# A gated recurrence on eight cores: two products with a blended weight in place of three with split weights, for five steps

## The edit

For steps 14 to 16 and the propagations after steps 12 and 16, a sum is two products, `w_hi v_hi + w_blend v_low`. With e = 1/64, `w_blend` is `w_hi + 65 w_lo` in f16 and `v_low` is `(1 + e) v - v_hi`; the sum is then (1 + e) times the wanted one, up to small terms, and so the seeds are scaled by 1 + e and the functions by its inverse. The four blended weights stand in the memory of `y` and of one slot of the ring. VectorE makes each in two halves, a scaling (`raise_low`) and a sum (`blend`), spread from before step 1 to step 13. The second product of a group comes later in TensorE's order, with other groups between. Nine squares in place of eight stand in steps 17 to 25, and one peak fewer is sought, two of them before step 1.

```diff
-SQUARE_STEPS = [14, 15, 16, 18, 19, 20, 22, 23]
+SQUARE_STEPS = [17, 18, 19, 20, 21, 22, 23, 24, 25]
-PEAK_STEPS = [1, 2, 3, 13, 14, 15, 17, 18, 19, 21, 22, 23]
+EARLY_PEAKS = 2
+PEAK_STEPS = [12, 13, 17, 18, 19, 21, 22, 23, 24]
+BLEND_SHIFT = 2.0 ** 6
+BLEND = 1.0 + 1.0 / BLEND_SHIFT
+BLENDED = [(H_BLOCK + g, half) for g in (*GATES, PR) for half in range(2)]
+RAISED_AT, BLENDED_AT = {0: [6, 7], 1: [0, 3], 2: [1, 4], 3: [2, 5]}, {1: [0], 2: [1], 3: [2], 4: [6], 5: [3], 9: [7], 13: [4, 5]}
...
+        y_blends, ring_blends = blends_in(y[:].rearrange("p t k c -> p (t k c)")), blends_in(ring[:, 0, :])
+        w_blend = {P_BLOCK: y_blends[:, 0], H_BLOCK + R: y_blends[:, 1], H_BLOCK + Z: ring_blends[:, 0], H_BLOCK + C: ring_blends[:, 1]}
...
-                nc.scalar.activation(dst[:], own_sums[g], func, scale=1.0 / SUM_SCALE).then_inc(own_done[g], 1)
+                nc.scalar.activation(dst[:], own_sums[g], func, scale=1.0 / (SUM_SCALE * scale_of(blends(n)))).then_inc(own_done[g], 1)
...
                         past_gate(C, past_cand, ACT.Tanh, n - 1)
+                        if n in SQUARE_STEPS:
+                            square(SQUARE_STEPS.index(n))
...
+            def raise_low(i):
+                b, half = BLENDED[i]
+                some = slice(half * HALF, (half + 1) * HALF)
+                dve.wait_ge(w_lo_ready, lows_to(b) - 1 + half)
+                nc.vector.tensor_scalar(w_blend[b][:, some], w_lo[:, b, some], BLEND_SHIFT + 1.0, None, ALU.mult).then_inc(w_raised, 1)
+            def blend(i):
+                b, half = BLENDED[i]
+                some = slice(half * HALF, (half + 1) * HALF)
+                dve.wait_ge(w_raised, raised_to(i))
+                nc.vector.tensor_tensor(w_blend[b][:, some], w_blend[b][:, some], w_hi[:, b, some], ALU.add).then_inc(w_blended, 1)
...
+            def low_part(low, whole, high, blended):
+                if blended:
+                    return nc.vector.scalar_tensor_tensor(low[:], whole[:], BLEND, high[:], ALU.mult, ALU.subtract)
+                return nc.vector.tensor_tensor(low[:], whole[:], high[:], ALU.subtract)
...
             split_w(R, 1)
+            peak(0)
             keep(11)
+            peak(1)
...
             keep(13)
+            for i in RAISED_AT[0]:
+                raise_low(i)
...
                     keep_state(n)
                     if n > 1:
+                        for i in BLENDED_AT.get(n, ()):
+                            blend(i)
                         past_pass_state(n)
...
                 if n < LAST:
                     past_reset(n)
+                for i in RAISED_AT.get(n, ()):
+                    raise_low(i)
+                if not after_prop(n) or n == 1:
+                    for i in BLENDED_AT.get(n, ()):
+                        blend(i)
...
+            def part_product(dst, weights, v):
+                for m in range(KT):
+                    for k in range(KT):
+                        last = product(dst[:, m, :], weights[:, k, m * P:(m + 1) * P], v[:, k, :])
+                return last
...
                 if after_prop(n):
                     if n > 1:
                         own_pass(n - 1)
+                        if pass_blends(n - 1):
+                            fill(n, R)
+                        own_pass_blend(n - 1)
                         past_candidate(n - 1)
-                    fill(n, R)
+                    if not pass_blends(n - 1):
+                        fill(n, R)
                     fill(n, Z)
...
                     own_gate(n, R)
-                    past_candidate(n - 1)
-                    own_gate(n, Z)
+                    if blends(n):
+                        own_gate(n, Z)
+                        own_gate_blend(n, R)
+                        past_candidate(n - 1)
+                        own_gate_blend(n, Z)
+                    else:
+                        past_candidate(n - 1)
+                        own_gate(n, Z)
                     fill(n, R)
...
                     own_candidate(n)
                     fill(n, Z)
+                    if blends(n):
+                        own_candidate_blend(n)
                 past_gate(n, R)
```

More of the change, by code:

```diff
@@ L46 @@
 assert OWN_WARM % PROP == 1 and PAST_WARM % PROP == 1 and STEPS % PROP == 1
-FULL_FROM, PASS_FULL_FROM = 14, 12
-assert FULL_FROM % PROP == 2 and PASS_FULL_FROM % PROP == 0 and PASS_FULL_FROM < FULL_FROM
+FULL_FROM, PASS_FULL_FROM, THREE_FROM = 14, 12, 17
+assert FULL_FROM % PROP == 2 and PASS_FULL_FROM % PROP == 0 and PASS_FULL_FROM < FULL_FROM and THREE_FROM % PROP == 1
+BLEND_SHIFT = 2.0 ** 6
+BLEND = 1.0 + 1.0 / BLEND_SHIFT
 QUADS = STEPS // PROP + 1
@@ L110 @@
 HALVED = range(PAST_LEN + 1, LAST)
-PEAK_STEPS = [1, 2, 3, 13, 14, 15, 17, 18, 19, 21, 22, 23]
+EARLY_PEAKS = 2
+PEAK_STEPS = [12, 13, 17, 18, 19, 21, 22, 23, 24]
 PAST_PEAKS = [17, 18, 19, 22]
-assert len(PEAK_STEPS) == PEAKS - 1 and len(PAST_PEAKS) == PAST_PIECES
+BLENDED = [(H_BLOCK + g, half) for g in (*GATES, PR) for half in range(2)]
+assert P_BLOCK == H_BLOCK + PR
+RAISED_AT, BLENDED_AT = {0: [6, 7], 1: [0, 3], 2: [1, 4], 3: [2, 5]}, {1: [0], 2: [1], 3: [2], 4: [6], 5: [3], 9: [7], 13: [4, 5]}
+assert len(PEAK_STEPS) + EARLY_PEAKS == PEAKS - 1 and len(PAST_PEAKS) == PAST_PIECES
 SPLIT_AHEAD = 2
@@ L176, in gru_kernel, with blends_in @@
         y_part = sb("y_part", [P, KT, CHUNKS])
+        def blends_in(store):
+            return store.bitcast(F16).rearrange("p (b k n) -> p b k n", b=2, k=KT)
+        y_blends, ring_blends = blends_in(y[:].rearrange("p t k c -> p (t k c)")), blends_in(ring[:, 0, :])
+        w_blend = {P_BLOCK: y_blends[:, 0], H_BLOCK + R: y_blends[:, 1], H_BLOCK + Z: ring_blends[:, 0], H_BLOCK + C: ring_blends[:, 1]}
         peaks, squares, ranges = sb("peaks", [P, PEAKS]), sb("squares", [P, SQUARES]), sb("ranges", [P, RANGES])
@@ L214, in gru_kernel @@
         peak_ready, square_ready, low_flags_ready, lows_counted = [sem(n) for n in ("peak_ready", "square_ready", "low_flags_ready", "lows_counted")]
+        w_raised, w_blended = sem("w_raised"), sem("w_blended")
         bias_ready, begin_ready = sem("bias_ready"), sem("begin_ready")
@@ L253, in step_lows, with blends, blends_after, pass_blends @@
             return n + 1 >= FULL_FROM or n % PROP == 0 and n >= PASS_FULL_FROM
+        def blends(n):
+            return FULL_FROM <= n < THREE_FROM
+        def blends_after(n):
+            return pass_blends(n) if n % PROP == 0 else blends(n + 1)
+        def pass_blends(n):
+            return PASS_FULL_FROM <= n < THREE_FROM
+        def raised_to(i):
+            return [j for n in sorted(RAISED_AT) for j in RAISED_AT[n]].index(i) + 1
+        def blended_to(g):
+            return [BLENDED[i] for n in sorted(BLENDED_AT) for i in BLENDED_AT[n]].index((H_BLOCK + g, 1)) + 1
+        def scale_of(blended):
+            return BLEND if blended else 1.0
         def lows_after(n):
@@ L497, in seed_pass @@
                 dst = p_sums(q, j)
-                nc.scalar.activation(dst, bias_seed[:, PR].unsqueeze(2).to_broadcast(list(dst.shape)), ACT.Copy).then_inc(p_seeded[j], 1)
+                scale = scale_of(j == 0 and pass_blends(q * PROP))
+                nc.scalar.activation(dst, bias_seed[:, PR].unsqueeze(2).to_broadcast(list(dst.shape)), ACT.Copy, scale=scale).then_inc(p_seeded[j], 1)
             def passed(j, dst, summed, done, q):
                 act.wait_ge(summed[PR], q + 1)
-                nc.scalar.activation(dst[:], p_sums(q, j), ACT.Tanh, scale=1.0 / SUM_SCALE).then_inc(done[PR], 1)
+                scale = scale_of(j == 0 and pass_blends(q * PROP))
+                nc.scalar.activation(dst[:], p_sums(q, j), ACT.Tanh, scale=1.0 / (SUM_SCALE * scale)).then_inc(done[PR], 1)
             def own_passed(q):
@@ L533, in seed @@
                 phase, first = own_at(n)
-                nc.scalar.activation(own_sums[g], x_sums[:, g, phase, :, first:first + OWN], ACT.Copy).then_inc(seeded[g], 1)
+                nc.scalar.activation(own_sums[g], x_sums[:, g, phase, :, first:first + OWN], ACT.Copy, scale=scale_of(blends(n))).then_inc(seeded[g], 1)
             def square(i):
@@ L770, in reset @@
                     dve.wait_ge(rh_ready, n - FULL_FROM + 1)
-                    nc.vector.tensor_tensor(rh_lo[:], rh[:], rh_hi[:], ALU.subtract).then_inc(rh_lo_ready, 1)
+                    low_part(rh_lo, rh, rh_hi, blends(n)).then_inc(rh_lo_ready, 1)
             def keep_state(n):
@@ L806, in new_state @@
                     dve.wait_ge(h_half_ready, halved_to(n)) if n in HALVED else None
-                    nc.vector.tensor_tensor(h_lo[:], new[:], h_hi[:], ALU.subtract).then_inc(h_lo_ready, 1)
+                    low_part(h_lo, new, h_hi, blends_after(n)).then_inc(h_lo_ready, 1)
             def first_state():
@@ L918, in _ @@
             keep(19)
-            peaks_sought = 0
+            peaks_sought = EARLY_PEAKS
             for n in range(1, STEPS):
@@ L1110, in own_gate @@
                     return
```

(27 more changed lines are left out.)

## What the kernel has to compute

```python
comb = concatenate([x_t, h]);  z = sigmoid(comb @ Wz + bz);  r = sigmoid(comb @ Wr + br)
h_cand = tanh(concatenate([x_t, r * h]) @ Wh + bh)
h_new = (1.0 - z) * h + z * h_cand
h_next = where(prop, tanh(h_new @ Wp + bp), h_new)      # prop at every 4th step
# y = h_new of every step; the result is x + y
```

## Where the time went without the edit

| | |
|---|---|
| median of 3 runs | 233.72 us (233.36 to 235.08) |
| profiled execution, its own time | 235.46 us |
| its span, slowest core (4) | 233.7 us (cores 230.5 to 233.7) |
| granted TensorE clock | 0.995 to 1.0 |
| busy: PE, DVE, ACT, POOL | 216.2, 178.3, 163.9, 32.1 us |
| share of the chain that ended last: PE, DVE, ACT | 70%, 9%, 4% |

### Profiler output for the unedited kernel

How to read it: one execution, slowest core, us unless ns; L and a number is a source line. 1 busy time by engine, 2 the same in 40 slices (tenths; PEclk the granted TensorE clock), 3 DMA queues, 4 the chain that set the end, 5 groups by cost and what they waited for, 6 DMA issues and landing times.

```text
span 233.7 us, 13217 instructions; the slowest of 8 cores (230.5 to 233.7 us)
## 1 busy us (share of the span) xinstructions
PE 216.2 (93%) x5832; PEld 204.0 (87%) x5832; DVE 178.3 (76%) x419; ACT 163.9 (70%) x414; POOL 32.1 (14%) x47
## 2 busy tenths in 40 slices
PE   2789999999998899999989999999999999899994
PEld 1367887889998899988989999999999999899983
DVE  0357689678987888887768777888967887788886
ACT  2457887478788886986877674877757685677841
POOL 0000000022222222233010000000013212322210
PEclk9999999999999999999999999999999999999999
DMA  5999999300000000000000000000000000200010
GB/s 92 241 304 322 316 296 325 119 3 6 3 3 3 6 4 4 6 3 6 3 3 6 4 6 3 3 6 4 6 3 3 7 3 6 94 6 3 7 72 25
DMA packets 5531, 13.60 MB, mean 58 GB/s; under 512 B 608, under 2 KB 3808, under 8 KB 4704
## 3 DMA queue, kind: packets, MB, share of 16 engines
q1 hardware_dynamic: 5184, 12.70, 17.8%
q10 hardware_dynamic: 288, 0.01, 0.1%
HBM read 11.66 MB, written 1.05 MB: 54 GB/s over the span
## 4 chain that ended last, share of the span: by engine, by line
PE 70%; DMA 9%; DVE 9%; SPq 4%; issue 4%; ACT 4%; DVEq 0%
PE own_bank L1046 34%; PE past_bank L1046 26%; DMA ring<-w_in 9%; PE spare L1198 5%; PE spare L1046 5%; SPq L398 2%; DVE h_hi L796 1%; SPq L411 1%; DVE taken L790 1%; ACT cand L479 1%; ACT w_store L462 1%; SPq L400 1%; DVE rh_hi L766 1%; DVE h_lo L807 1%; DVE hist L800 1%
## 5 line engine op out<-in xcount | busy, mean ns | idle before, releaser
L1046 PE MATMUL own_bank<-h_hi,w_store 128*128 128x65 f16 x1392 | 51.3, 193 | 1.9 <-DVE h_hi L828 0.7
L1046 PEld LDWEIGHTS own_bank<-h_hi,w_store 128*128 128x128 f16 x1392 | 46.2, 97 | 2.9 <-issue 2.5
L1046 PE MATMUL past_bank<-past_hi,w_store 128*128 128x64 f16 (+2 forms) x976 | 44.2, 199 | 0.7 <-issue 0.6
L1046 PEld LDWEIGHTS past_bank<-past_hi,w_store 128*128 128x128 f16 x976 | 37.9, 98 | 1.1 <-issue 1.0
L1046 PE MATMUL past_bank<-past_h,w_store 128*128 128x64 f16 x912 | 33.9, 194 | 0.6 <-DVE past_h L819 0.6
L534 ACT ACTIVATE own_bank<-x_sums 128x260 f32<-128x260 f32 x81 | 31.2, 391 | 4.2 <-DVE x_sums L706 2.3
L1046 PEld LDWEIGHTS past_bank<-past_h,w_store 128*128 128x128 f16 x912 | 30.0, 98 | 0.9 <-issue 0.6
L1198 PE MATMUL spare<-x_hi,w_store 128*128 128x272 f16 x192 | 27.6, 278 | 2.3 <-ACT x_hi L569 1.3
L1046 PE MATMUL own_bank<-rh_hi,w_store 128*128 128x65 f16 x640 | 24.0, 193 | 0.8 <-DVE rh_hi L766 0.8
L1198 PEld LDWEIGHTS spare<-x_hi,w_store 128*128 128x128 f16 x192 | 17.7, 97 | 7.4 <-issue 2.2
L1046 PEld LDWEIGHTS own_bank<-rh_hi,w_store 128*128 128x128 f16 x640 | 21.5, 97 | 1.4 <-issue 1.2
(11 more groups left out here) (112 smaller groups left out, 374.4 us busy)
## 6 DMA issues: line engine op xcount, KB each, us to landing
ring<-w_in SPq DMA_DIRECT2D x6, 1024.0 KB, 14.7
ring<-x_past_in SPq DMA_DIRECT2D x4, 780.0 KB, 12.7
ring<-w_in SPq DMA_DIRECT2D x4, 256.0 KB, 9.1
x_own<-x_own_in SPq DMA_DIRECT2D x2, 272.0 KB, 7.3
x_own<-x_own_in SPq DMA_DIRECT2D x1, 544.0 KB, 9.4
out<-y SPq DMA_DIRECT2D x1, 512.0 KB, 3.5
out<-y SPq DMA_DIRECT2D x1, 384.0 KB, 2.4
out<-y SPq DMA_DIRECT2D x1, 128.0 KB, 1.7
```

The costliest lines, as they stand in the source:

```text
L1046: return nc.tensor.matmul(dst, weights, v, start=False, stop=True, skip_group_check=True)
```

## Timing with the edit

The edit cost 1.3% of the run time.

The changed kernel takes 237.05 us (median of 10 runs, 236.56 to 238.05), the kernel before, measured again beside it, 233.82 us (233.36 to 235.45): a ratio of 1.0129, with a 95% interval of 1.0103 to 1.0156. It is slower by 1.3%, where 231.9 us were forecast, and the time lies outside the range. A ratio here compares runs in the faster of the chip's two states alone; one of the 13 runs of the kernel before that stand beside the first four experiments was in the slower one (250.77 us).

What follows compares the result with a forecast made beforehand. TensorE was taken to bound the steps with low parts: of 5.35 us saved about 3.1 remain, less 1.3 us given back for VectorE's and ScalarE's work, makes 1.8 us won: 231.9 us, range 229.3 to 234.6.

Steps and rivals of the forecast that it cites:

- The forecast of TensorE: Steps 14 to 16 and two propagations: 176 products fewer at 30.4 ns, 5.35 us, about 3.1 remaining after opened waits.
- 0.2 us ahead of the gates behind step 14: Step 14: with less cover for the way from the candidate's sums to h_hi, a wait of 0.2 us opens.
- 0.6 ahead of the h_hi of step 16: Step 16: only two groups (0.97 us) left to cover 1.6 us up to h_hi, so some 0.6 us open.
- 0.6 at the propagation after it: Step 17's fill, pulled ahead of the pass's second product, no longer covers prop and h_hi: 0.6 us.
- The 0.4 us for r_gate: Shorter cover for r_gate on TensorE opens a wait of 0.4 us.
- 0.4 us were counted for rh_lo in step 15: Step 15: TensorE's wait for rh_lo opens 0.4 us.
- The forecast of one scaling at 0.4 us, one f16 sum at 0.7, 8.8 us in all: VectorE's added work: eight pairs of an f16 scaling and an f16 sum, 1.1 us each pair, 8.8 us.
- most falls into idle time or takes the place of the peaks of steps 1 to 3 ... 1.5 for 1.28, 0.6 in all: VectorE, steps 1 to 3: new operations of 1.5 us replace 1.28 us peaks, costing 0.2 us a step, 0.6 in all.
- The forecast of the sums of steps 5, 9 and 13 ahead of past_h and taken: VectorE: sums standing ahead of past_h and taken cost 0.2, 0.2 and 0.6 us in steps 5, 9 and 13.
- part of it hides behind TensorE's own work; I count 1.3: Whole kernel: of 1.7 us given back, part hides behind TensorE's work, so 1.3 us are counted.
- The other side named in the prediction: f16 scalings and sums run at 1.22 us, steps 1 to 3, 5, 9, 13 grow, about 238 us; slower by over 1%: 0.14.
- for which 0.1 was counted: ScalarE's squares in steps 17, 21 and 25 may cost 0.1 us more.

Runs made afterwards that it cites:

- the first four experiments: Changed kernel without the sixteen operations (0.9941); kernel before with only these (1.0219); changed kernel with sums at step end (1.0131); with fill R put back (235.51 us).

## Review

### Why the prediction was wrong

**Main cause.** The kernel became slower because making the blended weights on VectorE costs about twice what the two-product form wins on TensorE. Without the sixteen scalings and sums, with all else of the change kept, the kernel took 231.95 us, 0.9941 of the kernel before (0.9908 to 0.9973); with them the ratio is 1.0129 (1.0103 to 1.0156). They cost 1.9%, 4.4 us. The same sixteen operations put into a kernel that keeps three products gave 238.12 us, a ratio of 1.0219, so that the two products win 0.9%, 2.1 us. The prediction had set the cost at 1.3 us, and there the direction was lost. The traces, one execution of each kernel, put 4.3 us on the sixteen operations: 1.7 in steps 2 to 5, where they and GpSimd wait for each other, 1.1 in step 14 and 0.7 in steps 6 and 10 (0.3 of it won back in steps 7 to 9), where a sum stands on the loop of the state, and 1.3 before step 1; the other steps win 0.15.

**The forecast of TensorE: 176 products, 5.35 us, of which about 3.1 remain.** The mechanism held, and the size was too high by over a third. From the kernel with the sixteen operations and three products to the changed one, steps 13 to 17 shrink by 1.95 us in the traces, and the times say 2.1. Some of the waits that the forecast took off came as told: 0.2 us ahead of the gates behind step 14, measured 0.16; 0.6 ahead of the h_hi of step 16, measured 0.64; 0.6 at the propagation after it, measured 0.70. The 0.4 us for r_gate came as 0.15, on six of eight cores, and where 0.4 us were counted for rh_lo in step 15 TensorE shows no wait. What was missing is what the early fill (the input products of the past, taken ahead of the propagation's second product) does besides opening the wait of 0.70. It holds up that second product (the fill's 16 matmuls of 128 columns take 1.07 us), and in step 13 it waits 0.46 us on core 0, 0.21 to 0.69 by core, for VectorE to seed its bank. With the fill put back behind the second product, step 17 took 0.76 us less and step 13 0.41 less, 1.2 together, of which the forecast had counted 0.6. The other half of the shortfall was not followed.

**The forecast of one scaling at 0.4 us, one f16 sum at 0.7, 8.8 us in all.** Right for the operation alone: 0.42 and 0.68. The Trainium skill, VectorE: DVE Perf Modes, section "The perf-mode tier table", puts a 16-bit tensor_scalar (the scaling) in the mode of four results a cycle and a tensor_tensor (the sum) in that of two, and the trace agrees: the next operation of VectorE starts 0.33 us after such a scaling starts, and 0.60 after such a sum. Wrong for the operation in its place, which took up to 0.90 and 0.93 us.

**The step that failed first: "most falls into idle time or takes the place of the peaks of steps 1 to 3 ... 1.5 for 1.28, 0.6 in all".** Steps 2 to 5 grew by 1.68 us. The trade was reckoned by durations, and a peak and a scaling of like duration are not alike. A peak (a reduction) ran beside GpSimd's past_kept, both undisturbed: 1.27 and 0.68 us, begun 0.09 us apart. A scaling or a sum does not: with one running, past_kept stretched from 0.67 to 0.86 and 1.00 us, and the next operation of VectorE took until past_kept had ended and its own work was done, a scaling 0.90 us in place of 0.42, and the h_hi of step 5, which is on the loop itself, 0.76 in place of 0.38 in the kernel before (0.30 alone). TensorE then waited 1.16 us for the rh_hi of step 4, where it had waited 0.34, and 0.65 for that h_hi, where it had not waited. With GpSimd's two operations cut to one column in each of four blocks, in the kernel before and in the changed one, steps 2 to 5 of the two differ by 0.05 us in place of 1.68: without GpSimd the trade by durations is even better than the 0.6 that was forecast. The Trainium skill says as much in SBUF — State Buffer, section "Who interferes with whom": the port pair that VectorE shares with GpSimd is an exclusive lock, taken by tensor_scalar in its two-port modes and, against a GpSimd operation that reads SBUF, by operations with two SBUF inputs, and never by tensor_reduce on this chip. All three forms behave so in these traces. The wait could be seen ahead of time. The trace of the kernel before has GpSimd's two operations in every step up to 13, and where one of VectorE's two-input operations met past_kept, at the end of step 4, it took 0.79 us in place of 0.42.

**What had no term at all.** The sum at the end of step 4 was not counted: it is the one that took 0.93 us and held up the h_hi of step 5. Nor were the two scalings before step 1. They stand ahead of the past's first state, and TensorE waits 1.18 us for it on all eight cores of every kernel that has them, and 0.51 us with the sixteen operations left out: 0.67 us.

**The forecast of the sums of steps 5, 9 and 13 ahead of past_h and taken: 0.2, 0.2 and 0.6 us.** The mechanism held and the size was half: steps 6, 10 and 14, into which these sums fall, grew by 0.40, 0.58 and 1.11, and by as much with GpSimd's work cut (0.46, 0.60 and 1.09). Without the sixteen operations they still grew by 0.14, 0.16 and 0.00, so 1.8 us are the sums'. In the kernel before, core 0, VectorE was idle between kept and taken for 0.41 us in step 5 and for 0.39 in step 13, which could not take in sums of 0.68 and 1.29 us; in step 13 the two sums kept TensorE waiting 0.94 us for past_h. Moving them to the end of their steps did not help (ratio 1.0131): there the two sums, stretched by GpSimd from 1.29 to 1.76 us, and a peak run straight into rh_hi, for which TensorE then waits 1.04 us.

**The step "part of it hides behind TensorE's own work; I count 1.3".** It had no row behind it, and it went the wrong way: 1.3 was less than even the 1.7 that had been added up, and the steps 2 to 14 show 3.3.

**The other side named in the prediction**, the sums and scalings running at 1.22 us each with about 238 us, did not happen as told: they run in their fast forms. The time came near it (237.05) by the waits between VectorE and GpSimd, the late sums and the start.

**Open.** Steps 18 to 28 lose 0.48 us in this pair of executions, 0.15 to 0.48 in all kernels with the moved peaks and squares, for which 0.1 was counted. Step 25, behind the peak of step 24, has 0.23 of it; step 26 has the other 0.25, and that varies from 0 to 0.8 by core. The moved peaks and squares were not tested on their own. Of the start, 0.67 us of the 1.3 us are shown by TensorE's wait for past_h; the rest is within what the start varies by, from 43.94 to 44.65 us between the five kernels that have the same start.

### What to carry to other kernels

Before work is put on a second engine to spare the first, measure how much slack that engine has in each step, from the end of one operation on the loop to the input of the next, not over the span: 76% busy here meant 0.4 us of room where a sum of 0.68 us was put. An exchange of one operation for another of like duration is even only if the new form gets along with what GpSimd does at that moment as the old one did: look in the trace for an operation of the new form that meets GpSimd's, and compare its duration with the shortest of its kind. And work that fills a wait is worth its length there; moved ahead of a product it delays that and opens the wait behind it.

### What was not expected of the hardware

A wait for GpSimd is not shown as idle time: it is in the duration of the instruction of VectorE. A scaling of 1,024 f16 columns reads 0.42 us or 0.90, and an h_hi of 260 columns 0.30 or 0.76, with an idle time of 0.0 ahead of either. So VectorE's busy time of 185.7 us holds waits, and the spread between the shortest and the longest of one form is the place to look for them.

From step 17 on most of the distances agree to 0.02 us between the cores of the kernel before (step 25 differs by 0.37), while steps 7, 8, 9, 12 and 13 differ by 0.36 to 0.86 us. With GpSimd cut, the step from rh_hi of 7 to that of 8 fell from 4.86 us (0.86 between the cores) to 4.51 (0.18), while step 12 kept its spread (0.51 and 0.56). That step 8 depends on which of GpSimd and VectorE comes first there is likely, and was not followed core by core.
